# Pairing the key and value projections of two head groups, and normalising heads in place, in a four-layer transformer block

## What was changed

The weights are laid out so that the 256 columns between q and qx hold, in an even group, the keys of that group and of the next, and in an odd group the values of the group before and of its own; the same for the context's kx and vx. An even unit projects both units' keys, an odd unit both units' values. The weights' split takes three pieces of 256 columns instead of four pieces. The projection is copied out whole in an even unit (1024 columns in one instruction), and in an odd unit as 512 columns of q and qx and 256 of values. The heads lie in `heads`, two pairs of units deep; `raw`, `nrm` and `nbias` are gone and the norm is written over its input. The sixth head's norm moves from ScalarE to GpSimd, behind the unit's 1/std; two small GpSimd instructions that made its bias are gone.

```diff
-        raw = place("raw", [P, 3, 2, 384], F32)
-        nrm = place("nrm", [P, 2, 6, DH], F32)
+        heads_ = place("heads", [P, 2, 2, 768], F32)
+        def head(u, i):
+            at = 256 + DH * (u % 2) if i % 3 == 2 else 512 * (u % 2) + DH * (i % 3)
+            return heads_[:, u // 2 % 2, i // 3, at:at + DH]
...
-        V = place("V", [P, G, 2, DH], F32)
+        V = place("V", [P, G // 2, 2, 2, DH], F32)
...
+        PIECES = ((0, 0), (1, 256), (3, 512)), ((0, 0), (2, 256), (3, 512))
...
-                if negative is not None:
-                    tt(negative, rows(0, 1)[:, 0, n - 1:n], consts[:, 0, 0:1], ALU.mult).then_inc(negative_done, 1)
...
-                pool.wait_ge(negative_done, u + 1)
-                nc.gpsimd.tensor_tensor(nbias[:, r, 1:2], nbias[:, r, 0:1], sm[:, r, RSTD, 5:6], ALU.mult)\
-                    .then_inc(nbias_done, 1)
+                nc.gpsimd.tensor_scalar(head(u, 5), head(u, 5), sm[:, r, MEAN, 5:6], sm[:, r, RSTD, 5:6],
+                                        ALU.subtract, ALU.mult).then_inc(norm5_done, 1)
...
# split_high (ScalarE), and the same in split_low (VectorE)
-                for t, (a, b) in enumerate(((0, 256), (256, 384), (384, 512), (512, 768))):
+                for t, a in PIECES[g % 2]:
+                    b = a + 256
...
             def evacuate_projection(u, g):
-                wait(act, norm_done, u - 2)
-                wait(act, norm5_done, u - 2)
-                wait(act, O_done, u - 6)
                 act.wait_ge(P_done, u + 1)
-                nc.scalar.activation(raw[:, u % 3], pP[:, :, 0:384], ACT.Identity)
-                nc.scalar.activation(V[:, g], pP[:, :, 384:512], ACT.Identity).then_inc(evP_done, 1)
+                if u % 2 == 0:
+                    wait(act, T_done, u - 2)
+                    nc.scalar.activation(heads_[:, u // 2 % 2, :, 0:512], pP, ACT.Identity).then_inc(evP_done, 1)
+                else:
+                    wait(act, T_done, u - 3)
+                    nc.scalar.activation(heads_[:, u // 2 % 2, :, 512:768], pP[:, :, 0:256], ACT.Identity)
+                    wait(act, O_done, u - 7)
+                    nc.scalar.activation(V[:, g // 2].rearrange("p b h d -> p b (h d)"), pP[:, :, 256:512], ACT.Identity)\
+                        .then_inc(evP_done, 1)
...
-            def normalise_last(u, g):
-                wait(act, T_done, u - 1)
-                act.wait_ge(nbias_done, u + 1)
-                nc.scalar.activation(nrm[:, g % 2, 5], raw[:, u % 3, 1, 2 * DH:3 * DH], ACT.Identity,
-                                     scale=sm[:, g % 2, RSTD, 5:6], bias=nbias[:, g % 2, 1:2]).then_inc(norm5_done, 1)
...
# head_norm (VectorE), five heads
-                    last = nc.vector.tensor_scalar(nrm[:, g % 2, i], raw[:, u % 3, i // 3, (i % 3) * DH:(i % 3 + 1) * DH],
-                                                   sm[:, g % 2, MEAN, i:i + 1], sm[:, g % 2, RSTD, i:i + 1],
+                    last = nc.vector.tensor_scalar(head(u, i), head(u, i), sm[:, g % 2, MEAN, i:i + 1], sm[:, g % 2, RSTD, i:i + 1],
                                                    ALU.subtract, ALU.mult)
...
# project (TensorE)
-                for t, (bank, a, w0, w1) in enumerate(((0, 0, 0, 256), (0, 256, 256, 384), (0, 384, 384, 512),
-                                                       (1, 0, 512, 768))):
+                for t, at in PIECES[g % 2]:
                     for k in range(KD):
                         for W in (WL, WH):
-                            mm(pP[:, bank, a:a + w1 - w0], XQ[:, b % 2, t, k], W[:, g, k, w0:w1],
+                            mm(pP[:, at // 512, at % 512:at % 512 + 256], XQ[:, b % 2, t, k], W[:, g, k, at:at + 256],
                                start=(k == 0 and W is WL), stop=(k == KD - 1 and W is WH))
```

More of the change, by code:

```diff
@@ L122, in flamingo @@
         sm = place("sm", [P, 2, 10, 6], F32)
-        nbias = place("nbias", [P, 2, 2], F32)
         lst = place("lst", [P, 6], F32)
@@ L261, in flamingo @@
         MEAN, RSTD = 4, 8
-        norm5_done, nbias_done, negative_done = sem("norm5_done"), sem("nbias_done"), sem("negative_done")
+        norm5_done = sem("norm5_done")
         LATER = NB
@@ L406, in _, with mean_rstd @@
             pool.wait_ge(consts_done, 1)
-            def mean_rstd(u, rows, stats, n, kind, ready, marks, negative=None, ready_at=None, eps=1):
+            def mean_rstd(u, rows, stats, n, kind, ready, marks, ready_at=None, eps=1):
                 hsums, hdiff, hd2, hscaled, hvar, heps, hrstd = marks
@@ L436, in heads @@
                 mean_rstd(u, lambda i, m: sm[:, r, i:i + m], lambda i, m: st[:, r, :, i:i + m]
-                          .rearrange("p n f -> p f n"), 6, 0, stats_done, h_marks, negative=nbias[:, r, 0:1])
+                          .rearrange("p n f -> p f n"), 6, 0, stats_done, h_marks)
                 pool.wait_ge(hstd, u + 1)
-                pool.wait_ge(negative_done, u + 1)
-                nc.gpsimd.tensor_tensor(nbias[:, r, 1:2], nbias[:, r, 0:1], sm[:, r, RSTD, 5:6], ALU.mult)\
-                    .then_inc(nbias_done, 1)
+                nc.gpsimd.tensor_scalar(head(u, 5), head(u, 5), sm[:, r, MEAN, 5:6], sm[:, r, RSTD, 5:6],
+                                        ALU.subtract, ALU.mult).then_inc(norm5_done, 1)
             def batch_rstd(c):
@@ L617, in step @@
                     out_scale(u, u % G)
-                u = live(LAG_NORM)
-                if u is not None:
-                    normalise_last(u, u % G)
                 u = live(LAG_EXP)
@@ L843, in head_stats @@
                 for i in range(6):
-                    last = nc.vector.bn_stats(st[:, g % 2, i], raw[:, u % 3, i // 3, (i % 3) * DH:(i % 3 + 1) * DH])
+                    last = nc.vector.bn_stats(st[:, g % 2, i], head(u, i))
                 last.then_inc(stats_done, 1)
@@ L1261, in transpose_heads @@
                            pTk[:, P:2 * P])[i]
-                    last = nc.tensor.transpose(dst, nrm[:, g % 2, i], ident[:, :])
+                    last = nc.tensor.transpose(dst, head(u, i), ident[:, :])
                 last.then_inc(T_done, 1)
@@ L1283, in values @@
                 for j in range(2):
-                    last = mm(pO[:, 2 * j:2 * j + 2], V[:, g, j], PT[:, g % 2, 2 * j:2 * j + 2], start=True, stop=True)
+                    last = mm(pO[:, 2 * j:2 * j + 2], V[:, g // 2, j, g % 2], PT[:, g % 2, 2 * j:2 * j + 2], start=True, stop=True)
                 last.then_inc(O_done, 1)
@@ L1590, with by_pair @@
     half = G * DH
-    wqkv = np.concatenate([by_group(a[L + "wq"], 256), by_group(a[L + "wk"], 128), by_group(a[L + "wv"], 128),
-                           by_group(a[L + "wqx"], 256)], axis=3)
-    wkvx = np.concatenate([by_group(kvx[:half], 128), by_group(kvx[half:], 128)], axis=3)
+    def by_pair(wk, wv):
+        two = [np.concatenate([w[:, 0::2], w[:, 1::2]], axis=3) for w in (by_group(wk, 128), by_group(wv, 128))]
+        return np.stack(two, axis=2).reshape(P, G, KD, 256)
+    wqkv = np.concatenate([by_group(a[L + "wq"], 256), by_pair(a[L + "wk"], a[L + "wv"]), by_group(a[L + "wqx"], 256)],
+                          axis=3)
+    wkvx = by_pair(kvx[:half], kvx[half:])
     wproj = a[L + "wproj"].reshape(DM, 2, G, 2, P).transpose(4, 2, 1, 3, 0).reshape(P, G, 4, DM)
```

## The program it belongs to

```python
ln_out = ln(hidden_states)                       # (8, 128, 256)
q  = fp8_linear(ln_out, wq,  q_in_scale)         # 8 groups x 2 heads x 128
k  = fp8_linear(ln_out, wk,  k_in_scale)         # 8 groups x 128
v  = fp8_linear(ln_out, wv,  v_in_scale)         # 8 groups x 128
qx = fp8_linear(ln_out, wqx, qx_in_scale)        # 8 groups x 2 heads x 128
kx, vx = split(cond @ w_kv_x.T)                  # each 8 groups x 128
q, k, qx, kx = (ln(t) for t in (q, k, qx, kx))   # over the 128 of each head
core = softmax(q @ k.T / sqrt(128)) @ v          # per group, 2 heads share k and v
xout = softmax(qx @ kx.T / sqrt(128)) @ vx
return fp8_linear(concat(core, xout), wproj)
```

## The kernel as it stood

| | |
|---|---|
| time, median of 3 runs | 704.97 us (703.37 to 708.66) |
| time of the profiled execution | 702.75 us |
| its span | 700.9 us |
| TensorE busy | 623.8 us (89%) |
| VectorE busy | 508.3 us (73%) |
| ScalarE busy | 494.2 us (71%) |
| GpSimd busy | 355.5 us (51%) |
| mean granted TensorE clock | 0.965 |

### One profiled run, no edit

How to read it: one execution, slowest core, us unless ns; L and a number is a source line. 1 busy time by engine, 2 the same in 40 slices (tenths; PEclk the granted TensorE clock), 3 DMA queues, 4 the chain that set the end, 5 groups by cost and what they waited for, 6 DMA issues and landing times.

```text
span 700.9 us, 14303 instructions
## 1 busy us (share of the span) xinstructions
PE 623.8 (89%) x4361; PEld 566.7 (81%) x4361; DVE 508.3 (73%) x1522; ACT 494.2 (71%) x1562; POOL 355.5 (51%) x790
## 2 busy tenths in 40 slices
PE   1779999999999999999999965899999886199995
PEld 1668999999999999999999954677778675199995
DVE  6999999999999999999998896664374576300000
ACT  6899999999999999999999986432222363032221
POOL 1697676776776876866666532840010124622222
PEclk9999999999999999999999998799999999579998
DMA  8851000000000000000004012760000391282000
GB/s 304 302 90 32 1 2 2 2 2 1 1 2 1 2 1 3 1 1 1 2 1 167 24 77 68 284 222 15 0 1 1 114 387 42 83 219 103 16 14 19
DMA packets 17483, 45.79 MB, mean 65 GB/s; under 512 B 2518, under 2 KB 11298, under 8 KB 14976
## 3 DMA queue, kind: packets, MB, share of 16 engines
q1 hardware_dynamic: 15296, 39.63, 16.1%
q0 software_dynamic: 2112, 5.25, 3.2%
HBM read 40.13 MB, written 7.10 MB: 67 GB/s over the span
## 4 chain that ended last, share of the span: by engine, by line
PE 75%; DVE 10%; ACT 6%; POOL 4%; issue 3%; DMA 1%; POOLq 0%; SPq 0%; DVEq 0%; ACTq 0%
PE PS L1243 15%; PE PS L1370 7%; PE PS L1270 7%; PE PS L1284 7%; PE PS L1246 7%; PE PS L1520 5%; PE PS L1388 5%; PE PS L1531 5%; PE PS L1262 5%; PE PS L1293 4%; PE PS L1277 3%; ACT prob L538 1%; PE PS L1379 1%; DVE WL L829 1%; POOL sm L431 1%
## 5 line engine op out<-in xcount | busy, mean ns | idle before, releaser
L417 POOL TENSOR_TENSOR sm<-st 128x6 f32<-128x6 f32 (+3 forms) x76 | 20.0, 264 | 232.5 <-DVE st L844 96.3
L1243 PE MATMUL PS<-WL,XQ 128*128 128x256 f32 (+1 forms) x512 | 128.0, 291 | 10.3 <-DVE WL L829 7.9
L1243 PE MATMUL PS<-WH,XQ 128*128 128x256 f32 (+1 forms) x512 | 122.0, 281 | 0.0
L431 POOL TENSOR_TENSOR sm<-sm,consts 128x6 f32<-128x6 f32 (+3 forms) x76 | 116.7, 1535 | 6.0
L1243 PEld LDWEIGHTS PS<-WL,XQ 128*128 128x128 f32 x512 | 98.8, 193 | 12.1 <-issue 8.3
L538 ACT ACTIVATE prob<-PS,nmax 128x128 f32<-128x128 f32 x256 | 100.1, 526 | 2.2 <-DVE nmax L838 2.2
L1243 PEld LDWEIGHTS PS<-WH,XQ 128*128 128x128 f32 x512 | 99.2, 194 | 0.0
L851 DVE TENSOR_SCALAR nrm<-raw,sm 128x128 f32<-128x128 f32 x320 | 89.6, 346 | 1.4 <-POOL sm L431 1.4
L844 DVE BATCH_NORM_STATS2 st<-raw 128x6 f32<-128x128 f32 x384 | 80.6, 279 | 13.3 <-ACT V L532 13.2
L579 ACT ACTIVATE CAT<-PS,rsm 128x128 bf16<-128x128 f32 x256 | 81.2, 505 | 3.3 <-PE PS L1284 3.0
L538 ACT ACTIVATION_READ_ACCUMULATOR prob<-PS,nmax 128x1 f32 x256 | 82.7, 366 | 0.0
(11 more groups left out here) (196 smaller groups left out, 1576.7 us busy)
## 6 DMA issues: line engine op xcount, KB each, us to landing
WI<-wiwo SPq DMA_DIRECT2D x8, 1024.0 KB, 8.5
WO<-wiwo SPq DMA_DIRECT2D x8, 1024.0 KB, 10.9
wraw<-wqkv SPq DMA_DIRECT2D x7, 768.0 KB, 9.9
W<-w SPq DMA_DIRECT2D x3, 1408.0 KB, 7.1
WX<-wkvx SPq DMA_DIRECT2D x8, 256.0 KB, 10.4
WP<-wproj POOLq DMA_DIRECT2D x4, 512.0 KB, 5.2
ein<-zeros SPq DMA_DIRECT2D x16, 80.6 KB, 1.9
eres<-zeros SPq DMA_DIRECT2D x16, 80.0 KB, 1.9
```

The source lines that it names most:

```text
L431: tt(rows(8, 1), rows(9, 1), const(0, 1), ALU.pow).then_inc(hrstd, 1)
L1243: mm(pP[:, bank, a:a + w1 - w0], XQ[:, b % 2, t, k], W[:, g, k, w0:w1], start=(k == 0 and W is WL), stop=(k == KD - 1 and W is WH))
```

## A guess before measuring

TensorE was taken as the tightest engine before, VectorE as the cap after. Gains of 8 us in the middle, 3 in the last batch and 2 in the first units sum to 13 us, giving 692 us, range 685 to 700.

## On the chip

Change in run time: -2.5%.

The changed kernel takes 686.36 us in the median of four runs (685.32 to 687.96), beside 705.24 us for the kernel before. The ratio is 0.9752, with a 95% interval of 0.9722 to 0.9783: about 17.5 us faster (15.3 to 19.6; the medians themselves lie 18.9 us apart). The forecast's range (692 us, 685 to 700) holds it, near its lower end: the gain is larger than the 13 us forecast. The span of the profiled execution falls from 700.9 to 684.1 us.

What follows compares the result with a forecast made beforehand.

Steps and rivals of the forecast that it cites:

- narrow matmuls cost nearly as much as wide ones: Attention, TensorE: four 256-column matmuls in place of eight of 128 save about 0.35 to 0.4 us in each unit.
- VectorE would cap the gain: Attention: VectorE keeps its whole work, so it and not TensorE's 0.4 us limits the gain per unit, to about 0.17 us.
- the cap leaves 0.17 us a unit, 8 us in 48 units: Middle of the attention: the gain VectorE allows is about 0.17 us a unit, 8 us over 48 units.
- The floor: Attention: VectorE, filling 48.15 of 50 us, needs at least about 5.85 us a unit.
- The term for the last batch: Last batch, no next one to prepare: VectorE fills only 44.56 of 50 us; eight units give nearly 0.4 each, 3 us.
- three weight pieces in place of four would give about 2 us in the first eight units: First units, where VectorE is the full engine: three pieces instead of four in its 16 weight splits give about 2 us.
- ScalarE would lose 0.45 us and then not matter: Attention: ScalarE loses the sixth head's norm and, in odd units, 256 copied columns, some 0.45 us; it then sets no pace.
- GpSimd would take the norm without harm: Attention: GpSimd waits 1.2 us a unit, so one 128x128 norm of about 0.6 us for two small instructions should fit.
- The feared loop of 6.3 us a unit: Strongest contrary case: GpSimd's new norm takes 2 us beside VectorE, time about 719 us; slower by over 1% had chance 0.04.

## Looking back

### Why the forecast was right, and where it was too small

The kernel is faster because TensorE, the only engine without idle time in the middle of the first attention (50.00 of 50 us), needs four matmuls less in each unit, and because ScalarE, which was almost as full (49.71), lost its head norm at the same time. With the whole change but the old number of matmuls it took 701.23 us, with the norm left on ScalarE 697.94 us, and with both parts 686.36 us. In the changed kernel VectorE sets the pace. A unit is the work on one batch and head group; there are 64, eight for each batch. The unit's time, over 32 units in the middle and over four in the last batch (from unit 56 to 60), with the busy times from 200 to 250 us:

| kernel | time, us | us a unit, middle | last batch | TensorE, VectorE, ScalarE busy of 50 us |
|---|---|---|---|---|
| before | 705.24 | 6.04 | 5.99 | 50.00, 48.15, 49.71 |
| norm moved to GpSimd alone | 703.5 | 6.02 | 5.99 | 50.00, 48.00, 47.31 |
| whole change, but keys and values in 128-column matmuls | 701.23 | 6.02 | 6.00 | 50.00, 47.92, 46.72 |
| pairing, with the norm on ScalarE | 697.94 | 5.93 | 5.84 | 48.77, 48.75, 50.00 |
| whole change | 686.36 | 5.80 | 5.58 | 49.30, 49.24, 48.80 |
| whole change, one head norm left out on VectorE | 679.58 | 5.67 | 5.58 | 49.88, 48.23, 49.43 |

**That narrow matmuls cost nearly as much as wide ones, and TensorE would save 0.35 to 0.4 us a unit: right.** The projection went from 1.93 to 1.52 us, and in the last batch, where VectorE has less to do, the whole unit fell by 0.41 us, from 5.99 to 5.58. With the matmuls alone split again, and all else as changed, the time was 701.23 us: the number of matmuls carries the gain. The Trainium skill, page "TensorE: Matmul & The Clock Gate", section "Back-to-back issue gap", says that in a stream of weight loads and matmuls both set the spacing, and puts it at about 81 ns for 128 columns. The trace is in line with the rule, as twice the columns hardly change the spacing, and not with the figure: here the starts of fp32r matmuls, each with its own weight load, lie 0.11 us apart at 128 columns and 0.12 at 256.

**That VectorE would cap the gain: right.** With one 128x128 norm less in each unit on VectorE the changed kernel falls from 686.36 to 679.58 us, and TensorE is nearly full again (49.88 of 50 us).

**That the cap leaves 0.17 us a unit, 8 us in 48 units: too small. This is the step that made the forecast 692 us and not 687 to 688.** Those 48 units gave 12.7 us, 0.26 each. Two things were mis-sized. The floor was put at 5.85 us, where VectorE's 48.15 of 50 us and the measured unit of 6.04 us give 5.82, and the unit came to 5.80; from 6.04 this is 0.24 us. (The forecast's own 6.05 and 5.85 us leave 0.20 and not 0.17 us, and the 25 units in 150 us that it gives for 6.05 are 6.00 each.) Even that reading overstates the need: in the changed kernel VectorE is busy 49.24 / 50 x 5.80 = 5.71 us a unit with the same instructions. Why the same work shows less busy time there, no run says. And the last eight of the 48 units behave like the last batch, most likely because the preparation of the next batch runs out there (VectorE's last two instructions for it start at 346.01 and 350.86 us of the kernel before, whose units 48 to 56 run from 331 to 379 us): they gave 3.2 us, 0.40 each. The term for the last batch held: 2.42 us from unit 56 to 62, 0.40 each (forecast 3 us in eight units).

**That three weight pieces in place of four would give about 2 us in the first eight units: the size came out (2.7 us), mostly by luck.** Two of VectorE's 16 weight splits took 2.63 us before and 2.37 us after, from start to start, so all 16 do save 2.1 us. But 12 of them lie ahead of the maxima that VectorE takes of unit 0's scores, and these start no earlier than before (38.15 and 38.06 us). The four behind them are worth 0.5 us. The larger part, 1.4 us, arises between units 0 and 1, where VectorE waited 1.36 us for GpSimd's 1/std before and at most 0.2 us after. That step took 8.3 us before and 6.8 after; it took 6.9 us with the norm's move alone and all four pieces, and 8.0 us with three pieces and the norm left on ScalarE. So it goes with the norm and not with the pieces, by one trace of each; how the norm's place does it is not shown.

**That ScalarE would lose 0.45 us and then not matter: half right, and its part was not named.** The norm does take 0.39 us in ScalarE's queue (253.58 to 253.97 us in the kernel before). But no columns are saved in the copies: the odd units copy 512 and 512 columns (128x512 for `V`, keys or values of both the tokens and the context), not 512 and 256 as the forecast and the description of the change have it, so every unit copies 1024 as before. The forecast had taken ScalarE's relief as a by-product. It is a condition: the pairing with the norm left on ScalarE gave 1.0%, the norm's move alone 0.2% (interval from 0.5% faster to 0.1% slower), both together 2.5%. With the pairing alone ScalarE is busy 50.00 of 50 us, with hardly a gap, and TensorE waits for the exponentials. The effects do not add, because the slowest of three nearly equal engines sets the unit: TensorE at 6.04 us before, ScalarE at 5.93 with the pairing alone, VectorE at 5.80 after.

**That GpSimd would take the norm without harm: right in the outcome, with a wrong price.** The norm takes 0.94 us on GpSimd, not about 0.6. It fits, as GpSimd still waits 19.7 us in 150 for the statistics (29.1 before). The feared loop of 6.3 us a unit, which would have made the time 719 us, did not come about; it rested on a norm of 2 us.

### What to carry to other kernels

Where several engines are within a few per cent of full, work out the time of one unit on each of them from the distances between starts, and take the largest as the forecast; relief of one engine alone is worth only the distance to the next. When a pipeline's side work ends early, price its last units by the shorter load. Where TensorE sets the pace, matmuls with a narrow moving operand are worth merging even when the result serves two iterations: here 128 columns cost 0.11 us and 256 cost 0.12.

### What was not expected of the hardware

The same GpSimd power of 128x6 (L434) takes from 1.34 to 2.46 us in the changed kernel, and its length goes with what VectorE runs beside it (the profile's spans on GpSimd are rough). Of the 64 in the first attention, the 34 that overlap at most one of VectorE's TENSOR_TENSOR instructions, which have two inputs, took 1.34 to 1.69 us; the 13 that overlap four took 2.45 us each. The timeline of GpSimd and then of VectorE, changed kernel:

```profile
251.47 1.59 POOL L434 TENSOR_TENSOR sm<-sm,consts 128x6 f32<-128x6 f32 x1
...
257.62 2.45 POOL L434 TENSOR_TENSOR sm<-sm,consts 128x6 f32<-128x6 f32 x1
...
257.59 0.67 DVE L803 TENSOR_TENSOR qy<-lnT,rsc 128x512 bf16<-128x512 f32 x1
258.19 0.67 DVE L798 TENSOR_TENSOR CAT<-CAT,cm 128x1024 bf16<-128x1024 bf16 x1
258.90 0.69 DVE L872 TENSOR_TENSOR CAT<-CAT,cm 128x1024 bf16<-128x1024 bf16 x1
```

The long one began as VectorE began three two-input instructions in a row, and met a fourth at 259.72 us; the short one (251.47 to 253.06) stood mostly beside single-input ones. The Trainium skill, page "SBUF — State Buffer", section "SBUF: two separate sides", says that VectorE and GpSimd share a port pair, and that between a VectorE instruction with two SBUF inputs and a GpSimd instruction that reads SBUF it is an exclusive lock: whichever starts first holds it for its whole length, and the other blocks. The trace fits this in part: GpSimd's instruction is 0.86 us longer, but VectorE's three keep their 0.67 to 0.69 us with the power under way beside them. No run here isolated it.
